# Pairwise bilinear tower: 256 of 780 pairs with batch rows on the partitions, summed along the row on ScalarE and VectorE

## The edit

Of the 200 units of a group 64 take another form, "b": for the field pairs k below 16 (32 fields i) and the last 8 fields j, 256 of the 780 pairs. A b unit is one k and one tile of 128 batch rows. V of the 128 rows, 32 columns at a time, is the stationary operand and 512 columns of weights (8 fields j of 64) are the moving one, so the result has batch rows on the partitions. VectorE multiplies it by the rows of the 8 fields as they were gathered (VN, kept without a transpose) into PB. The sums over 64 elements are then taken along the free axis: for two of three b units by 16 ScalarE activations of 64 columns with an accumulated output, for the third by one VectorE reduction of 1024 elements. They land in zB, and 8 TensorE transposes for each group bring zB onto the partitions as two tiles of z. The other 136 units of a group keep the old form; their quads fall from 100 to 68. P goes from 12 to 8 slots, the gather ring from 6 to 4, the b units are spread among the others, and the weights come in chunks of mixed units. The first part of z (four quads) is now summed in two halves, which one VectorE addition for each group joins.

```diff
+JP = 4
+J0 = PAIRS - JP
+B_ROWS = 16
+B_PAIRS = 2 * B_ROWS * 2 * JP
+def row_items(k):
+    last = J0 if k < B_ROWS else PAIRS
+    out = [("b", k)] if k < B_ROWS else []
+    out += [("a", k, jp) for jp in range(last - 1, k, -1)]
+    return out + ([("d", k)] if k % 2 == 0 else [])
...
+def group_units(g):
+    out, owed, due = [], [], 0
     for k in reversed(range(PAIRS)):
-        out += [(k, jp) for jp in range(PAIRS - 1, k, -1)]
-        if k % 2 == 0:
-            out.append((k, k))
-    return out
-UNITS = unit_list()
-NU = len(UNITS)
-QUADS = NU // 2
-ZT = 7
-FIRST_QUADS = QUADS - 32 * (ZT // 2)
+        items = row_items(k)
+        if items and items[0][0] == "b":
+            owed += [("b", k, t) for t in range(TILES[g])]
+            items = items[1:]
+        for item in items:
+            out.append(item)
+            due = min(due + (0.75 if g == 0 else 0.53), 1)
+            if owed and due == 1:
+                out.append(owed.pop(0))
+                due = 0
+    tail = [u for u in out if u[0] != "b"][-8:]
+    return [u for u in out if u not in tail] + owed + tail
+GROUP_UNITS = [group_units(_g) for _g in range(GROUPS)]
+U0 = [sum(len(_u) for _u in GROUP_UNITS[:_g]) for _g in range(GROUPS + 1)]
+UNITS = [(_g, _u) for _g in range(GROUPS) for _u in GROUP_UNITS[_g]]
+TOTAL = len(UNITS)
+A_AT = [_n for _n in range(TOTAL) if UNITS[_n][1][0] != "b"]
+B_AT = [_n for _n in range(TOTAL) if UNITS[_n][1][0] == "b"]
...
+def on_act(i):
+    return i % 3 != 2
+def act_sums(i):
+    return sum(on_act(x) for x in range(i))
+def v_slot(g, k):
+    return 2 * J0 + k - J0 if k >= J0 else g % 2 * J0 + k
+U_SLOTS, P_SLOTS, PB_SLOTS, STAGE_SLOTS = 3, 8, 3, 4
+LAG = 3
...
 def red_at(q):
-    batch = 2 * q // BATCH
-    return min((batch + 2) * BATCH - 0.5 + 0.0001 * (q % BATCH), TOTAL - 0.4 + 0.0001 * q)
+    return min(A_AT[2 * q + 1] + LAG + 0.1, TOTAL - 0.4 + 0.0001 * q)
...
+    steps += [(B_AT[i] + 1.5 + 0.2 * j, ("sum", i, j)) for i in range(len(B_AT)) if on_act(i) for j in range(4 * JP)]
...
-        V = sb("V", [P128, 2, PAIRS, GB])
-        wf = sb("wf", [P128, W_SLOTS, W_UNITS * W_COLS])
+        V = sb("V", [P128, 2 * J0 + JP, GB])
+        VN = sb("VN", [P128, 2, GB // P128, WB_COLS])
+        wf = sb("wf", [P128, W_SLOTS, CHUNK])
         P = sb("P", [P128, P_SLOTS, 2, GB])
+        PB = sb("PB", [P128, PB_SLOTS, 2, WB_COLS])
+        zB = sb("zB", [P128, GB // P128, B_PAIRS])
...
+        def natural_rows(m, t):
+            g, r = divmod(m, PAIRS)
+            if r < JP:
+                at = P128 * (JP - 1 - r)
+                return VN[:, g % 2, t, at:at + P128]
+            return stage[:, stage_index(m) % STAGE_SLOTS, t, :]
+        def landed(m):
+            r = m % PAIRS
+            return natural[r] if r < JP else gathered[stage_index(m) % STAGE_SLOTS]
...
+                if kind == "sum":
+                    n = B_AT[g]
+                    (group, (_, k, t)), (b, j) = UNITS[n], divmod(x, 2 * JP)
+                    at = 4 * JP * (B_ROWS - 1 - k) + x
+                    if x == 0:
+                        act.wait_ge(mul_done, n + 1)
+                        wait(act, ztr_done, group)
+                    p = PB[:, g % PB_SLOTS, b, D * j:D * j + D]
+                    last = act.activation(p, p, ACT.Copy, accum_out=zB[:, t, at:at + 1])
+                    if x == 4 * JP - 1:
+                        last.then_inc(sums_act, 1)
+                    continue
...
+            def row_sums(n):
+                g, (_, k, t) = UNITS[n]
+                i = B_INDEX[n]
+                at = 4 * JP * (B_ROWS - 1 - k)
+                dve.wait_ge(mul_done, n + 1)
+                wait(dve, ztr_done, g)
+                dve.tensor_reduce(zB[:, t, at:at + 4 * JP],
+                                  PB[:, i % PB_SLOTS, :, :].rearrange("p b (j e) -> p (b j) e", e=D), AX.X, ALU.add
+                                  ).then_inc(sums_dve, 1)
+            owed = None
             for n in range(TOTAL):
-                g, x = divmod(n, NU)
-                k, jp = UNITS[x]
-                slot = U_AT[("main", g, x)] % U_SLOTS
-                if k == jp:
-                    v = V[:, g % 2, k:k + 2, :]
+                g, unit = UNITS[n]
+                rows, slot, k = SIZES[g], U_AT[("main", g, n)] % U_SLOTS, unit[1]
+                dve.wait_ge(main_done, n + 1)
+                if unit[0] == "b":
+                    i = B_INDEX[n] - PB_SLOTS
+                    if i >= 0 and on_act(i):
+                        dve.wait_ge(sums_act, act_sums(i + 1))
+                    elif i >= 0:
+                        dve.wait_ge(sums_dve, i + 1 - act_sums(i + 1))
+                    v = VN[:, g % 2, unit[2]:unit[2] + 1, :].to_broadcast([P128, 2, WB_COLS])
+                    dve.tensor_tensor(PB[:, B_INDEX[n] % PB_SLOTS, :, :], Ups[:, slot, :, :], v, ALU.mult
+                                      ).then_inc(mul_done, 1)
                 else:
-                    v = V[:, g % 2, jp:jp + 1, :].to_broadcast([P128, 2, GB])
-                dve.wait_ge(main_done, n + 1)
-                wait(dve, red_done, (n - P_SLOTS) // 2 + 1)
-                dve.tensor_tensor(P[:, n % P_SLOTS, :, :], Ups[:, slot, :, :], v, ALU.mult).then_inc(mul_done, 1)
+                    if unit[0] == "d":
+                        v = V[:, v_slot(g, k):v_slot(g, k) + 2, :rows]
+                    else:
+                        jp = v_slot(g, unit[2])
+                        v = V[:, jp:jp + 1, :rows].to_broadcast([P128, 2, rows])
+                    wait(dve, red_done, (A_INDEX[n] - P_SLOTS) // 2 + 1)
+                    dve.tensor_tensor(P[:, A_INDEX[n] % P_SLOTS, :, :rows], Ups[:, slot, :, :rows], v, ALU.mult
+                                      ).then_inc(mul_done, 1)
+                if owed is not None:
+                    row_sums(owed)
+                owed = n if unit[0] == "b" and not on_act(B_INDEX[n]) else None
+                if n in Z0_BEFORE:
+                    g = Z0_BEFORE[n]
+                    z0 = z[:, z0_tile(g), :SIZES[g]]
+                    dve.wait_ge(z0_copied, g + 1)
+                    dve.tensor_tensor(z0, Zps[:, 1, :SIZES[g]], z0, ALU.add).then_inc(z0_done, 1)
...
+                    unit = UNITS[x][1]
+                    k = unit[1]
+                    c, at = w_of(x)
+                    pe.wait_ge(wf_loaded[c % W_SLOTS], 16 * (c // W_SLOTS + 1))
                     pe.wait_ge(v_done, g * PAIRS + PAIRS - k)
                     for strip in range(4):
+                        out = slice(32 * strip, 32 * strip + 32)
                         for b in range(2):
-                            rows, out = slice(D * b, D * b + D), slice(32 * strip, 32 * strip + 32)
-                            pair = k + 1 if b and k == jp else k
-                            at = u * W_COLS + 32 * strip
-                            last = pe.matmul(Ups[out, slot, b, :], wf[rows, c % W_SLOTS, at:at + 32],
-                                             V[rows, g % 2, pair, :], start=True, stop=True)
+                            rows = slice(D * b, D * b + D)
+                            if unit[0] == "b":
+                                r0 = P128 * unit[2] + 32 * strip
+                                last = pe.matmul(Ups[out, slot, b, :], V[rows, v_slot(g, k), r0:r0 + 32],
+                                                 wf[rows, c % W_SLOTS, at:at + WB_COLS], start=True, stop=True)
+                            else:
+                                field = k + 1 if unit[0] == "d" and b else k
+                                last = pe.matmul(Ups[out, slot, b, :size],
+                                                 wf[rows, c % W_SLOTS, at + 32 * strip:at + 32 * strip + 32],
+                                                 V[rows, v_slot(g, field), :size], start=True, stop=True)
                     last.then_inc(main_done, 1)
                 elif kind == "red":
                     part, at = z_part(x)
-                    pe.wait_ge(mul_done, g * NU + 2 * x + 2)
+                    second = A_AT[2 * (g * QUADS + x) + 1]
...
                         for h in range(2):
                             rows = slice(D * h, D * h + D)
-                            last = pe.matmul(Zps[out, h, :], half[rows, 31 - at:63 - at],
-                                             P[rows, n % P_SLOTS, strip % 2, :], start=start, stop=stop)
+                            to = at if part else at + PART_ENDS[0] * h
+                            last = pe.matmul(Zps[out, h, :size], sel[rows, 31 - to:63 - to],
+                                             P[rows, a % P_SLOTS, strip % 2, :size],
+                                             start=at == 0, stop=x + 1 == PART_ENDS[part])
                     last.then_inc(red_done, 1)
+                elif kind == "ztr":
+                    pe.wait_ge(sums_act, act_sums(B0[g + 1]))
+                    pe.wait_ge(sums_dve, B0[g + 1] - act_sums(B0[g + 1]))
```

(190 more changed lines are left out.)

155 lines of the change are left out of this document (82 added, 73 removed).

## What the kernel has to compute

```python
# e: [2048, 40, 64], row ids[b, f] of table f;  W: [780, 64, 64];  all fp32
i_idx, j_idx = np.triu_indices(40, k=1)
viW = einsum("bpd,pde->bpe", e[:, i_idx, :], W)
z = einsum("bpe,bpe->bp", viW, e[:, j_idx, :])      # [2048, 780]
h = concatenate([z, dense_ctx], axis=1)             # [2048, 796]
h = maximum(h @ W_top1 + b_top1, 0)                 # 512
h = maximum(h @ W_top2 + b_top2, 0)                 # 256
y = h @ W_top3                                      # [2048, 1]
```

## The kernel as it stood

| | |
|---|---|
| time, median of 3 runs | 1300.43 us (1300.18 to 1300.45) |
| profiled execution | 1301.54 us, span 1299.4 us, mean granted clock 0.992 |
| TensorE matmul busy | 1243.0 us (96%) |
| VectorE busy | 930.8 us (72%) |
| GpSimd busy | 604.4 us (47%) |
| ScalarE busy | 81.5 us (6%) |
| MLP matmuls busy (L363, L370, L376) | 99.6 + 29.2 + 7.5 us, for four groups |
| 0 to 60 us | TensorE busy 21.92 us, GpSimd 43.25 us |
| 60 to 110 us | TensorE busy 41.12 us, VectorE 30.59 us |
| 340 to 660 us | TensorE busy 317.89 us with 5056 matmuls, VectorE 239.90 us |

### Profiler output for the unedited kernel

The page is one execution under the profiler, slowest core; times in us unless marked ns, Lnnn a source line. Parts: engine busy times, 40 slices in busy tenths (PEclk is TensorE's granted clock), DMA queues, the critical chain, the costliest instruction groups (busy, mean ns, idle before and its releaser), DMA issues.

```text
span 1299.4 us, 42902 instructions
## 1 busy us (share of the span) xinstructions
PE 1243.0 (96%) x19696; PEld 445.4 (34%) x19696; DVE 930.8 (72%) x805; ACT 81.5 (6%) x125; POOL 604.4 (47%) x646
## 2 busy tenths in 40 slices
PE   1598999999999999999999999999999999999999
PEld 0133333333333333333333333333333333333333
DVE  0366888888636888888854688888874578888970
ACT  0000000000000000000010000000000000000001
POOL 6777773555423555555533455555542255520000
PEclk9799999999999999999999999999999999999999
DMA  4222322223111222222311222222221122212100
GB/s 166 49 62 63 82 69 61 78 63 77 45 51 34 65 77 63 68 76 62 82 34 34 55 65 79 63 78 65 62 61 52 32 60 70 74 51 63 43 3 0
DMA packets 33562, 79.01 MB, mean 61 GB/s; under 512 B 12069, under 2 KB 12581, under 8 KB 33257
## 3 DMA queue, kind: packets, MB, share of 16 engines
q1 hardware_dynamic: 12768, 55.13, 13.9%
q0 software_dynamic: 20480, 21.01, 8.6%
q10 hardware_dynamic: 136, 0.14, 0.0%
HBM read 76.22 MB, written 0.01 MB: 59 GB/s over the span
## 4 chain that ended last, share of the span: by engine, by line
PE 86%; POOL 6%; issue 5%; DVE 3%; DMA 0%; DVEq 0%; ACT 0%
PE Ups L335 48%; PE Zps L353 25%; PE Ups L363 8%; POOL stage L228 6%; DVE P L292 3%; PE Ups L370 2%; PE Ups L320 2%; PE Zps L348 1%; PE Ups L376 1%; DMA idx<-ids 0%; DMA stage<-tbl,idx 0%; DVEq L193 0%; ACT ys L268 0%
## 5 line engine op out<-in xcount | busy, mean ns | idle before, releaser
L292 DVE TENSOR_TENSOR P<-Ups,V 128x1024 f32<-128x1024 f32 x800 | 930.4, 1217 | 331.2 <-PE Ups L335 327.1
L228 POOL DMA_INDIRECT stage<-tbl,idx x640 | 603.7, 943 | 541.8 <-DVE P L292 408.2
L335 PE MATMUL Ups<-V,wf 64*32 64x512 f32 x12800 | 753.0, 595 | 13.3 <-DVE P L292 7.1
L335 PEld LDWEIGHTS Ups<-V,wf 64*32 64x32 f32 x12800 | 231.8, 107 | 441.7 <-issue 288.7
L353 PE MATMUL Zps<-P,half 64*32 64x512 f32 x6144 | 370.9, 591 | 0.0
L353 PEld LDWEIGHTS Zps<-P,half 64*32 64x32 f32 x6144 | 121.2, 107 | 208.0 <-issue 166.1
L363 PE MATMUL Ups<-z,w1s 128*128 128x512 f32 x224 | 99.6, 598 | 0.0
L241 ACT COPY V<-Ups 128x512 f32<-128x512 f32 x80 | 46.9, 586 | 791.3 <-PE Ups L320 791.3
L320 PE MATMUL Ups<-ident,stage 128*128 128x128 f32 x320 | 54.6, 295 | 40.9 <-DMA stage<-tbl,idx 40.8
L320 PEld LDWEIGHTS Ups<-ident,stage 128*128 128x128 f32 x320 | 35.0, 145 | 107.9 <-DVE P L292 57.3
L363 PEld LDWEIGHTS Ups<-z,w1s 128*128 128x128 f32 x224 | 41.5, 190 | 58.2 <-issue 48.2
(11 more groups left out here) (12 smaller groups left out, 2.6 us busy)
## 6 DMA issues: line engine op xcount, KB each, us to landing
wf<-w_units SPq DMA_DIRECT2D x80, 640.0 KB, 4.0
stage<-tbl,idx POOLq DMA_INDIRECT x640
w1s<-w SPq DMA_DIRECT2D x1, 1792.0 KB, 11.6
w2s<-w SPq DMA_DIRECT2D x1, 512.0 KB, 12.1
idx<-ids SPq DMA_DIRECT2D x1, 320.0 KB, 3.0
z<-dense_t ACTq DMA_DIRECT2D x4, 32.0 KB, 1.8
y<-ys ACTq DMA_DIRECT2D x4, 2.0 KB
w3s<-w SPq DMA_DIRECT2D x1, 1.0 KB, 11.6
```

What stands on the lines that cost most here:

```text
L228: pool.indirect_dma_start(out=stage[:, m % STAGE_SLOTS, t, D * f:D * f + D], out_offset=None, in_=tables[field][:, :], in_offset=bass.Indi ...
L292: dve.tensor_tensor(P[:, n % P_SLOTS, :, :], Ups[:, slot, :, :], v, ALU.mult).then_inc(mul_done, 1)
L335: last = pe.matmul(Ups[out, slot, b, :], wf[rows, c % W_SLOTS, at:at + 32], V[rows, g % 2, pair, :], start=True, stop=True)
```

## A guess before measuring

TensorE bounds before; after, TensorE takes about 75 us beside the MLP and VectorE 210 elsewhere, about 290 a group with waits against 312. Saving 22 per middle group, 15 to 20 at first and last, about 80, gives 1218 us, range 1188 to 1262.

## Measured

The kernel now needs 0.89% less time.

The changed kernel takes 1288.62 us, the median of 7 runs (1288.33 to 1289.51), beside 1300.31 us for the kernel before (8 runs). The ratio is 0.9911 with a 95% interval of 0.99 to 0.9922. It is faster by 12 us, where 82 were forecast.

The account below looks back on a forecast made before the run.

Parts of the forecast that it names:

- 110 us off TensorE's path: TensorE, all groups: 32 quads a group removed, 128 in all at 0.86 us, make 110 us.
- The price of TensorE's quads: TensorE's sums of P: a quad takes 0.86 us, as does a unit; 128 quads are removed.
- VectorE's pace: VectorE outside the MLP: 1.28 us a unit with reductions, 164 units or 210 us a group.
- The first group saves 15 to 20 us: First group, held by gathers at its start: saves perhaps 15 to 20 us, less than a middle group's 22.
- ScalarE off the path if the b units are spread evenly: ScalarE's 2736 sums: 580 to 860 us, 2.3 to 3.4 us per b unit, which comes every 3.7 us.
- The stretch that TensorE bounds: Where the MLP runs, 36 units of a group: TensorE sets the pace, about 75 us.
- The price of ScalarE's sums: ScalarE: one activation of 64 columns with accumulated output takes 213 to 315 ns; no row shows that output's price.
- the danger: ScalarE: at 450 ns an activation, 4.8 us a b unit, PB fills; about 1370 us. Slower had chance 0.10.

## Review

### Why the prediction was wrong

The forecast was 1218 us, from 1188 to 1262, and the kernel takes 1288.6. The way was right, faster, and the size was not.

Units are counted through the four groups, 200 each, and a stretch of units is timed by the ends of VectorE's products. The even stretches are those behind the start, without the MLP (the three dense layers) and without a group's last ten units. By group, the forecast had savings of 15 to 20, 22, 22 and 15 to 20 us, with the last MLP in the last group. The groups saved -13, 9, 12 and 4.

**Main cause.** The forecast took 110 us off TensorE's path, for the quad sums (TensorE's sums of P) that fall away. They didn't come off the end, mainly because VectorE had little room for the sums that moved to it. With VectorE's 85 reductions reading 4 of 64 elements, and every wait kept, the kernel takes 1231.15 us, 57.5 less. TensorE is then busy 117.63 of 117.80 us in the middle of a group. With the full reductions VectorE is busy 114.29 of them and TensorE waits. The forecast had counted this, though, with 95 us for the reductions. What it put at nothing is the order of the units: at the start and at the ends of the groups it costs 43 of the 56 us that the change gains elsewhere.

**The price of TensorE's quads: right.** The forecast had 0.86 us for each of 128 quads. With the reductions narrow, the units 460 to 590 take 159.0 us where the kernel before took 179.2: 20.2 us for 20 quads fewer. The quads' own share is 17.2 us; of the other 3 us 1.4 was idle time before, and two sets of four transposes fewer stand in the stretch.

**VectorE's pace: right.** The forecast had 1.28 us for a unit with its share of reductions. In units 460 to 590 it is 169.1 / 130 = 1.30, with 4.6 us idle. One product costs 1215 ns in the trace and one reduction 1207, and either starts 1.13 us after the last (the forecast's 1.155 is a run of four overlapping products, 4.62 us, divided by four). The Trainium skill, "VectorE: DVE Perf Modes", section "The perf-mode tier table", lists the reduction in the 1× mode in every case, like a product of two fp32 tensors or one with a PSUM operand. The trace agrees, with 1207 ns beside 1215 for 1024 elements.

**The first group saves 15 to 20 us: wrong, its 200 units lose 13.** The forecast looked at the gathers, which set the pace at the start, and not at the order in which units use them. The new order puts one b unit after every two old ones, so b units whose row is there stand behind a transpose that waits for the next gather, 9.32 us the first time. The 30th unit ends at 120.8 us instead of 96.1. With the first rows' b units placed right after their transposes, in the first group alone, it ends at 102.8 us and the kernel takes 1270.48 us, 18.1 less. About 13 of these come from the start, and about 6 from the end of the first group, where this order leaves no b units in a row. The first group then saves 6 us. What else the 30th unit loses, 6.7 us, is in part the sums' doing: with both kinds of sums narrow as well it ends at 98.4 us.

**ScalarE off the path if the b units are spread evenly: right, but at the groups' ends they aren't.** The order puts what is left of the b units in front of a group's last eight old ones (`+ owed + tail` in the diff), four in a row. The first three fill PB's slots, ScalarE needs 3.8 us for each that it sums, and in the last group VectorE waits 4.54 us for a slot. The last ten units of the four groups take 19.8, 17.6, 15.0 and 19.7 us, beside 13.6 three times and 12.6 before: about 19 us, which the forecast put at nothing. Where an order of the same work has none in a row, they are back at 14.0, 14.0, 14.4 and 12.5 us. The first of these is of the kernel just told; the others are of one with 26 b units instead of 17 among the first 60 of each later group and fewer behind, which takes 1270.49 us, 18.1 less, 11.4 of it at the ends. The last group, for which the forecast had 15 to 20 us, saves 4: its even stretch gains 5.6 and its last ten units lose 7.

**The stretch that TensorE bounds: mis-sized.** The forecast had 36 units beside the MLP at TensorE's mean unit of the new mix, 75 us with the MLP's 34, and VectorE's 1.28 us for every other unit. By these terms the first 37 units of a group take 76.3 us. They take 81.8, 82.7 and 82.4 us in the later groups, beside 85.0 before. With VectorE's reductions narrow they take 81.3, so TensorE does bound them, but at more than it was given: the 75 us hold none of the transposes, and 14 quads run there where the mean mix would have 12.6 (16 ran before). VectorE idles 35 us there and can't use them for the sums it does later. Together with the groups' ends and some idle time in the even stretches, groups two and three came to 301.7 and 298.7 us against 310.8 before, 9 and 12 us saved for the forecast's 22 each.

**The price of ScalarE's sums: right, the danger didn't come.** The forecast had 213 to 315 ns for one activation and feared 450 with its accumulated output. The timeline has 0.24 us from one sum to the next, since the activation (242 ns) and the reading of the accumulator (188 ns) overlap. The Trainium skill, "ScalarE: Activation LUTs", section "What ACT_TABLE_LOAD costs", gives 186 ns plus 0.833 ns an element for an activation with immediate operands, which would be 239 ns for 64; the trace agrees. With ScalarE's sums at 4 of 64 elements the kernel takes 1284.16 us, 4.5 less, all of it outside the even stretches.

**The sum.** With the early b units of the first group and both kinds of sums narrow the kernel takes 1216.23 us, but without work that the forecast's 1218 included: that the two agree is chance. Of the 72.4 us below the changed kernel the narrow reductions alone bring 57.5, the order in the first group 18.1 and ScalarE's sums 4.5, with 8 us counted twice. The two better orders, 18.1 us each with all work kept, touch different groups. If they add up, the kernel would take about 1252 us, inside the forecast's range of 1188 to 1262. This is an estimate; no run has both. P's eight slots and the four gather slots, fewer than before, were not put back alone in any run. In the later groups' even stretches TensorE idles 0.3 us and less with them in the run of 1216.23 us, so there they cost nothing.

### What to carry to other kernels

When work moves from the bounding engine to one that is nearly as busy (here 1.13 us a unit beside 1.28), compute the new bound stretch by stretch, with the operations that really stand in each: an engine that idles a third of the time in one stretch and bounds the next has no spare time for the second. Print the order of the new operations and look at its edges. What is left over may stand in a row at the end, where it fills a ring of three slots. At a start that waits for loads, check that whatever is ready stands ahead of the next wait in an engine's order. A total that comes out as expected doesn't show its reason: read the stretches that were to change, too.

### What the runs showed of the hardware that was not expected

An activation with an accumulated output shows as two instructions, an ACTIVATE and an ACTIVATION_READ_ACCUMULATOR. On ScalarE's timeline of the changed kernel they overlap:

```profile
500.86 0.24 ACT L408 ACTIVATE PB<-PB 128x64 f32<-128x64 f32 x1
...
501.00 0.19 ACT L408 ACTIVATION_READ_ACCUMULATOR PB<-PB 128x1 f32 x1
501.09 0.24 ACT L408 ACTIVATE PB<-PB 128x64 f32<-128x64 f32 x1
```

A sum of 64 elements costs 0.24 us of pace (500.86 to 501.09). With 4 elements the activation falls from 242 to 191 ns, the reading stays at 188 and the pace is 0.19 us, so most of the price is fixed.
